# Reordered moments, attention and last layer, and one part of the first step issued by ACT's queue, in a four-layer graph network on eight cores

## The chip, the cores and the metric

The kernel runs on all eight cores of one Trainium2 chip. Each core has a matrix engine (TensorE, PE in the profile; its weight loads are PEld), VectorE (DVE), ScalarE (ACT), GpSimd (POOL) and SyncE (SP), which here only issues transfers. The engines run their own instruction streams in order and wait for each other by semaphores. The metric is the device time in microseconds of the slowest core, as the median of several runs.

## The reference

The input is x, 128 graphs of 64 nodes with 128 features, and adj, a 64 x 64 matrix for each. Four layers follow each other, each as layernorm(x + layer(x, adj)):

- Layer 0, two rounds: for all pairs (i, j) of nodes, relu(h_i Wi + h_j Wj + b1) goes through a second matrix, is weighted by adj_ij and summed over j, and added to h.
- Layer 1, attention: scores relu(pre_i + pre_j) . a2 for all pairs, masked where adj is 0, softmax over j, and relu(h_self + weights . h_nb).
- Layer 2: for all pairs, y = relu(hi_i + hj_j + b1) W2 + b2, a layernorm over the features of y, and the sum over j weighted by adj.
- Layer 3: relu(A_norm x W + b) with a symmetrically normalised adj.

## The kernel before

Each core has 16 graphs, as 8 units of two. The work is written out by hand as five instruction streams, with semaphores for every hand-over.

**Near steps.** Layer 0 is 16 steps (two rounds of 8 units), and the second half of layer 2 is 8 more, steps 16 to 23. A step projects a unit, splits the projection into three bfloat16 parts (`near_split`, on POOL; of step 0 on DVE), lays these out in a tile `spread` by small transfers (`near_flatten`: two transfers for a part), and then works on 8 tiles: PE spreads one into PSUM (line 410), DVE forms the maximum (line 608), PE sums four tiles at a time with windows made of adj (line 457). In the middle of a run of steps, the ring (`near_ring`), one of the 8 tiles goes by ACT and POOL, and three PSUM banks are used; in the last two steps DVE makes all tiles, in two banks. After a step ACT copies its sums (line 559), POOL adds them up (`near_select`), PE and ACT turn them, and POOL makes a base (`near_base`, in the tile `f_sums`) and adds the result to x (`near_join`, line 681). Then DVE makes the moments of the new x for the layernorm: statistics of a unit (`near_stats`, line 616), the aggregate of a group (`norm_var`, line 768), the root on ACT (`norm_std`, line 773), the reciprocal and the shift on DVE (`norm_rstd`, lines 779 and 781).

**First step.** SP issues the first two parts of step 0's spread, POOL the third. PE's first spread waits for all three.

**Attention (layer 1).** Two halves of four units. In each, 16 tiles of pairs are made: 10 or 11 by DVE (line 876), the others by POOL (line 888) and rectified by ACT (line 893). PE scores them in the order of positions 0 to 15 (line 905); `POOL_POS` says which positions are POOL's. POOL's two buffers come free when the score of the form before the last is made. Between the positions stand the projections of the next half or layer, the transposes of the neighbours' features (`l1_neighbours_pe`, line 336, copied by ACT in line 1006), the turn of the softmax weights and the combination. ACT's exponential and its roots need different function tables, which load by themselves (ACT_TABLE_LOAD).

**Layer 2.** 32 tiles. DVE forms one (line 1057), and DVE (line 1063, the tiles in `CLIPPED_BY_DVE`) or ACT (line 1075) rectifies it; PE multiplies its two halves (line 1092), ACT squares them (line 1099), PE sums the squares (line 1111). The last two scores of layer 1 stand behind the products of tiles 1 and 2.

**Last layer.** Three groups of units (4, 2, 2). For each: ACT stages (line 1152), PE gathers (1170), ACT copies (1177), PE multiplies (1184), DVE scales (1193), takes the maximum and adds (`l3_take`, 1203) with statistics (1207), then moments, and half of the results by DVE (1212), half by ACT (1218); SP writes each group out. All groups use the same two banks, so a gather waits for the copy of the group before. The end of DVE's order:

```python
            near_select_dve(v, NEAR - 1)
            norm_rstd(v, 2, 1)
            l3_scale(v, 0)
            near_join_dve(v, NEAR - 1)
            near_stats(v, NEAR - 2)
            near_stats(v, NEAR - 1)
            norm_var(v, 2, 2)
            l3_take(v, 0)
            norm_rstd(v, 2, 2)
```

## Time and profile before

| what | value |
|---|---|
| median of 3 runs | 478.3 us (477.75 to 479.01) |
| the profiled execution | 478.75 us |
| its span on core 7, the slowest | 475.9 us |
| spans of the eight cores | 472.6 to 475.9 us |
| PE, DVE, ACT, POOL busy on core 7 | 429.3, 386.8, 263.9, 229.1 us |

The span runs from the first to the last instruction of a core; the time of the execution is a little longer. A busy share over the whole span says little here, since each stage has its own limit. "Idle before" in a timeline is the time for which an engine stood before an instruction, and the arrow names what ended it.

### The profile page before, as it was taken

What the parts mean: (1) busy time and instruction counts of PE and PEld (TensorE: products, weight loads), DVE (VectorE), ACT (ScalarE), POOL (GpSimd) and SP (SyncE); (2) the same over time, 40 slices, a digit from 0 to 9 for tenths busy, and PEclk for the clock granted to TensorE, in tenths of its full rate; (3) what the DMA queues carried; (4) which work ended last, traced back from release to release, by engine and by line L of the source; (5) the groups of instructions that cost most, each with busy time, mean ns of one, the idle gap of its engine ahead of it and who ended that gap; (6) DMA issues with size and microseconds to landing.
All of it is one profiled execution on the core that took longest, in us unless ns stands there. A gap on an engine that the chain in (4) does not pass through costs nothing.

```text
span 475.9 us, 7181 instructions; the slowest of 8 cores (472.6 to 475.9 us)
## 1 busy us (share of the span) xinstructions
PE 429.3 (90%) x2578; PEld 156.7 (33%) x2578; DVE 386.8 (81%) x394; ACT 263.9 (55%) x473; POOL 229.1 (48%) x317
## 2 busy tenths in 40 slices
PE   3789999999979799788999899999999998998882
PEld 2233333333322242223233333333333233332331
DVE  5899999999998988879799461887544489998886
ACT  3157665555643367677586486677666633453323
POOL 2678888888962778890041000001033015798451
PEclk9999999999999799799999999999999999999995
DMA  3740000000000000000000000000000000000001
GB/s 101 210 121 12 15 11 12 15 10 17 11 9 1 1 1 1 1 0 1 0 1 0 0 1 1 1 1 0 0 3 12 3 10 10 9 12 14 1 1 44
DMA packets 12489, 8.05 MB, mean 17 GB/s; under 512 B 10272, under 2 KB 11296, under 8 KB 12456
## 3 DMA queue, kind: packets, MB, share of 16 engines
q1 hardware_dynamic: 11672, 6.20, 5.0%
q0 software_dynamic: 352, 1.08, 0.7%
q8 instruction: 20, 0.33, 0.3%
q10 hardware_dynamic: 432, 0.33, 0.3%
q14 instruction: 13, 0.11, 0.1%
HBM read 4.72 MB, written 0.52 MB: 11 GB/s over the span
## 4 chain that ended last, share of the span: by engine, by line
PE 62%; POOL 11%; DVE 10%; ACT 7%; issue 5%; DMA 3%; SPq 1%; POOLq 0%; ACTq 0%; DVEq 0%
PE wide L1092 21%; PE sums_b L457 12%; DVE pairs L608 5%; PE wide L410 5%; PE sums_b L1111 3%; PE side L1111 3%; POOL pool_tile L888 3%; PE side L410 2%; POOL pool_tile L432 2%; DMA spread<-parts 2%; PE sums_b L905 2%; PE side L905 2%; ACT pool_tile L1099 2%; PE misc L376 1%; DVE pairs L876 1%
## 5 line engine op out<-in xcount | busy, mean ns | idle before, releaser
L608 DVE TENSOR_TENSOR pairs<-wide,c_neg 128x1024 f32<-128x1024 f32 x130 | 153.9, 1215 | 7.6 <-PE wide L410 6.3
L1092 PE MATMUL wide<-pairs,w 128*128 128x512 f32 x256 | 121.3, 608 | 1.3 <-ACT pairs L1075 1.3
L457 PE MATMUL sums_b<-pairs,windows 128*32 128x512 f32 x768 | 102.3, 605 | 0.9 <-DVE pairs L608 0.7
L1057 DVE TENSOR_TENSOR pairs<-p,q 128x2048 f32<-128x2048 f32 (+1 forms) x33 | 73.5, 2245 | 34.6 <-PE wide L1092 24.6
L1099 ACT ACTIVATE pool_tile<-wide,cols 128x1024 f32<-128x1024 f32 x64 | 71.0, 1114 | 39.6 <-PE wide L1092 39.0
L608 DVE TENSOR_TENSOR pairs<-side,c_neg 128x1024 f32<-128x1024 f32 x46 | 56.1, 1219 | 17.5 <-PE side L410 17.3
L1092 PEld LDWEIGHTS wide<-pairs,w 128*128 128x128 f32 x256 | 45.0, 189 | 69.4 <-issue 64.1
L410 PE MATMUL wide<-spread,sel 64*128 64x512 bf16 x280 | 52.1, 391 | 8.0 <-DVE pairs L608 7.2
L559 ACT ACTIVATE r_sb<-sums_b,block_of 128x128 f32<-128x128 f32 x92 | 26.2, 368 | 40.6 <-PE sums_b L457 40.6
L432 POOL TENSOR_TENSOR pool_tile<-pool_tile,c_pos 128x1024 f32<-128x1024 f32 x16 | 37.9, 2368 | 15.3 <-ACT pool_tile L422 15.3
L876 DVE TENSOR_TENSOR pairs<-p,wide 128x2048 f32<-128x2048 f32 x19 | 42.3, 2278 | 1.0 <-ACT wide L846 1.0
L888 POOL TENSOR_TENSOR pool_tile<-p,q 128x2048 f32<-128x2048 f32 x11 | 39.7, 3622 | 6.0 <-PE side L905 5.1
L1134 POOL TENSOR_TENSOR weights<-inv_rows,adj_rows 128x512 f32<-128x512 f32 x2 | 2.6, 1288 | 79.8 <-DVE inv_rows L1128 79.8
L641 POOL TENSOR_TENSOR a_full<-a_sb,rows 128x128 f32<-128x128 f32 x23 | 14.4, 625 | 54.3 <-ACT a_sb L533 54.2
L1075 ACT ACTIVATE pairs<-pairs 128x2048 f32<-128x2048 f32 x16 | 30.4, 1902 | 1.2 <-DVE pairs L1057 1.2
L566 ACT COPY rt_sb<-misc 128x128 f32<-128x128 f32 x24 | 6.3, 264 | 43.7 <-PE misc L474 43.7
L410 PEld LDWEIGHTS wide<-spread,sel 64*128 64x128 bf16 x280 | 12.4, 94 | 54.1 <-DVE pairs L608 37.0
L653 POOL TENSOR_TENSOR r_half<-r_sb 128x256 f32<-128x256 f32 x23 | 16.8, 729 | 23.2 <-issue 21.9
L457 PEld LDWEIGHTS sums_b<-pairs,windows 128*32 128x32 f32 x768 | 15.6, 108 | 32.9 <-issue 24.5
L410 PE MATMUL side<-spread,sel 64*128 64x512 bf16 x104 | 20.5, 392 | 5.7 <-DMA spread<-parts 3.8
L893 ACT ACTIVATE pool_tile<-pool_tile 128x2048 f32<-128x2048 f32 x11 | 21.0, 1908 | 3.5 <-POOL pool_tile L888 3.5
L1063 DVE TENSOR_SCALAR pairs<-pairs 128x2048 f32<-128x2048 f32 x15 | 20.4, 1363 | 0.5
(199 smaller groups left out, 577.5 us busy)
## 6 DMA issues: line engine op xcount, KB each, us to landing
spread<-parts SPq DMA_DIRECT2D x142, 16.0 KB
w<-in_mats SPq DMA_DIRECT2D x1, 768.0 KB, 11.3
rows<-in_row_pack SPq DMA_DIRECT2D x1, 640.0 KB, 7.8
adj_rows<-in_adj_rows_d POOLq DMA_DIRECT2D x1, 512.0 KB, 5.2
adj_loops<-in_adj_diag POOLq DMA_DIRECT2D x1, 512.0 KB, 5.8
x<-in_x_nodes SPq DMA_DIRECT2D x1, 512.0 KB, 9.0
x_t<-in_x_feats SPq DMA_DIRECT2D x1, 384.0 KB, 7.1
adj_blocks<-in_adj_cross SPq DMA_DIRECT2D x1, 320.0 KB, 6.7
```

The source lines that it names most:

```text
L410: m = nc.tensor.matmul(near_bank(n)[:, h * CH:(h + 1) * CH], sel[of_half, b, :], spread[of_half, s % 2, k * CH:(k + 1) * CH], start=True, ...
L432: nc.gpsimd.tensor_tensor(at, at, c_pos[:, s % 4].unsqueeze(2).to_broadcast([P, 2, 4, D]), ALU.add) \
L457: m = nc.tensor.matmul(near_sums[32 * q:32 * q + 32, :], windows[:, s % 4, q, 32 * k:32 * k + 32], pairs[:, pairs_slot(s, k), at * CH:(at ...
L559: m = nc.scalar.activation(r_sb[:, e, :], near_sums[:, e * D:(e + 1) * D], ACT.Copy, scale=block_of[:, e:e + 1])
L608: nc.vector.tensor_tensor(pairs[:, pairs_slot(s, k), b * 2 * CH:(b + 1) * 2 * CH].rearrange("p (h i d) -> p h i d", h=2, d=D), near_bank(n ...
L876: nc.vector.tensor_tensor(tile_out(forms[:, form_slot("l1", g, n), :]), a, c, ALU.max).then_inc(l1["formed"], 1)
L888: nc.gpsimd.tensor_tensor(tile_out(pool_tile[:, m % 2, :]), a, c, ALU.subtract).then_inc(l1["pooled"], 1)
L1057: nc.vector.tensor_tensor(out_of[:, rows_of], a[:, rows_of], c[:, rows_of], ALU.add) \
L1075: nc.scalar.activation(slot, slot, ACT.Relu).then_inc(l2["relued"], 1)
L1092: m = nc.tensor.matmul(wide[h][:, c * CH:(c + 1) * CH], w[:, W2C, :], forms[:, form_slot("l2", tile), (2 * h + c) * CH:(2 * h + c + 1) * C ...
L1099: nc.scalar.activation(squares[:, tile % 2, h, :], wide[h][:, :], ACT.Square, bias=cols[:, C_B2C:C_B2C + 1]) \
L1111: m = nc.tensor.matmul(scores[g][32 * q:32 * q + 32, :], window_mean[:, 31 - t:63 - t], squares[:, tile % 2, q // 2, (q % 2) * CH:(q % 2 + ...
```

## The change

Seven things, in the order of the program:

- ACT's queue issues the middle part of step 0's spread (two transfers), after its copies for step 0; SP issues only the first part. On ACT the window copies of steps 0 to 2 stand before the copy of x_t for step 2.
- Moments: the statistics of the unit at the end of a ring and the aggregate of its group move behind the first two forms of the next step; ACT's root moves behind the copies of the sums.
- `f_sums` has two sets, so that POOL makes the base of the last unit of a run before the join of the one before.
- Attention: the neighbours' transposes of the first half move from position 5 of the first half to behind position 0 of the second, those of the second half from position 12 to position 6, and the turn, the next projections and one POOL position move ahead by one or two; `hn` has a second tile, `s_t`. A root of a constant, `sqrt_of_one`, stands behind `copy_blocks`. Score 13 goes behind the first product of layer 2.
- Tile 1 of layer 2 is rectified by DVE and not by ACT, and the halves of tile 0 are rectified on both sides of ACT's last rectification of layer 1.
- Last layer: the third group has banks and slots of its own; POOL makes DVE's results of the first two groups.
- DVE's order at the end: statistics earlier, the reciprocal of the last staging ahead of the first take.

```diff
-POOL_POS = ((4, 6, 9, 12, 14), (1, 3, 6, 8, 11, 13))
+POOL_POS = ((4, 6, 9, 12, 14), (1, 3, 6, 7, 11, 13))
-CLIPPED_BY_DVE = tuple(range(2, NG * TILES, 2))
+CLIPPED_BY_DVE = (1,) + tuple(range(2, NG * TILES, 2))
-        f_sums = sb("f_sums", [P, 3, D])
+        f_sums = sb("f_sums", [P, 2, 3, D])
+        hn_of = (hn, s_t)
+        sqrt_of_one = sb("sqrt_of_one", [P, 1])
@@ near_stats_by
-            first, last_ring = (NEAR_L0, NEAR - 3) if l2b(s) else (NU, NEAR_L0 - 3)
-            if near_ring(s):
-                at = s - 3 if k == 0 and near_ring(s - 1) else s - 2 if (s, k) == (last_ring, 3) else -1
+            first = NEAR_L0 if l2b(s) else NU
+            if k == 0 and near_ring(s - 1):
+                at = s - 3
             else:
-                at = s - 2 if k == 2 else -1
+                at = s - 2 if k == 2 and not near_ring(s) else -1
@@ near_base
-            after(g_eng, near["x_new"], s)
+            after(g_eng, near["x_new"], s - 1)
@@ near_sp
-            for part in range(PARTS if s > 0 else PARTS - 1):
+            for part in range(PARTS) if s > 0 else (0,):
@@ l2_square
+            if tile == 0:
+                act.wait_ge(l1["scored"], scored_after(1, LATE_POS[0] - 1))
@@ l3_gather (copy, output, scale and take alike)
-            after(pe, l3["gathered_out"], g)
+            if g == 1:
+                pe.wait_ge(l3["gathered_out"], 1)
+            bank = wide[0] if g == 2 else sums_a
@@ new
+        def l3_result_pool(g_eng, g):
+            g_eng.wait_ge(norm_ready[3][g], 1)
+            for u in L3_GROUPS[g][::2]:
+                nc.gpsimd.tensor_scalar(y[:, u, :], x[:, u, :], node[:, u, RSTD:RSTD + 1], node[:, u, SHIFT:SHIFT + 1],
+                                        ALU.mult, ALU.add).then_inc(l3["y_pool"], 1)
@@ POOL, at the end of a run (both runs alike)
-            near_finish(g_eng, NEAR_L0 - 2)
+            near_base(g_eng, NEAR_L0 - 2)
             near_base(g_eng, NEAR_L0 - 1)
+            near_join(g_eng, nc.gpsimd, NEAR_L0 - 2)
@@ DVE
-                    if (s, k) == (NU + GU + 1, 3):
+                    if (s, k) == (NU + GU + 2, 0):
                         norm_var(v, 0, 0)
...
             norm_rstd(v, 2, 1)
+            near_stats(v, NEAR - 2)
             l3_scale(v, 0)
             near_join_dve(v, NEAR - 1)
-            near_stats(v, NEAR - 2)
             near_stats(v, NEAR - 1)
             norm_var(v, 2, 2)
+            norm_rstd(v, 2, 2)
             l3_take(v, 0)
-            norm_rstd(v, 2, 2)
...
@@ ACT
             near_copy_ac(act, 0)
+            act.wait_ge(spread_zero, 1)
+            near_flatten(act, 0, 1, flat[0])
             near_copy_ac(act, 1)
-            near_copy_xt(act, 2)
             for s in range(3):
                 near_window(act, s)
+            near_copy_xt(act, 2)
...
             l1_relu(act, 0, 4)
-            l1_neighbours_act(act, 0)
             l1_copy_c(act, 1)
             l1_exp(act, 0)
             l1_relu(act, 1, 0)
+            l1_neighbours_act(act, 0)
             l1_relu(act, 1, 1)
             copy_blocks(act, l1, 0, misc)
+            nc.scalar.activation(sqrt_of_one[:, :], ones[:, :], ACT.Sqrt).then_inc(table_in, 1)
...
+            l1_neighbours_act(act, 1)
+            l2_relu_half(act, 0)
             l1_relu(act, 1, 5)
-            l2_relu(act, 0)
-            l1_neighbours_act(act, 1)
+            l2_relu_half(act, 1)
             for tile in range(NG * TILES):
                 l2_square(act, tile, 0)
-                if tile == 0:
-                    l2_relu(act, 1)
@@ PE
-            for pos in range(LATE_POS[0]):
+            for pos in range(LATE_POS[0] - 1):
                 l1_score(pe, 1, pos)
-                if pos == 2:
+                if pos == 0:
+                    l1_neighbours_pe(pe, 0)
+                if pos == 1:
                     pe.wait_ge(l1["c_out"], 2)
                     turn_weights(pe, l1, 0, misc)
                 if pos == 3:
                     l1_combine(pe, 0, wide[0][:, 0:CH])
-                if pos == 8:
+                if pos == 6:
+                    l1_neighbours_pe(pe, 1)
                     l2_lin_pe(pe, 0, 0)
-                if pos == 9:
+                if pos == 7:
                     l2_lin_pe(pe, 0, 1)
                     l2_lin_pe(pe, 0, 2)
-                if pos == 12:
-                    l1_neighbours_pe(pe, 1)
             for tile in range(NG * TILES):
                 l2_product(pe, tile, 0)
                 if tile > 0:
                     l2_mean(pe, tile - 1)
+                else:
+                    l1_score(pe, 1, LATE_POS[0] - 1)
```

## Rows read from the trace of the kernel before

**Rows 1.** The page, its first line.

```profile
span 475.9 us, 7181 instructions; the slowest of 8 cores (472.6 to 475.9 us)
```

**Rows 2.** Busy time by stretch: us, busy and instructions by engine, granted clock, DMA.

```profile
80.00:120.00 40.00, 40.00 (x303) 14.58 (x301) 38.74 (x36) 22.74 (x61) 34.41 (x55) 1.00 0.06 14
...
158.40:162.00 3.60, 1.09 (x12) 0.18 (x12) 3.60 (x3) 1.14 (x4) 3.34 (x6) 0.97 0.01 2
162.00:166.00 4.00, 4.00 (x18) 1.73 (x22) 4.00 (x3) 0.58 (x2) 4.00 (x2) 0.50 0.00 0
...
189.70:193.80 4.10, 0.04 (x4) 0.00 (x0) 4.03 (x5) 3.29 (x3) 4.10 (x2) 0.84 0.00 0
193.80:196.00 2.20, 2.15 (x12) 0.59 (x16) 2.17 (x3) 1.80 (x2) 1.50 (x3) 0.50 0.00 0
...
207.50:209.40 1.90, 0.00 (x1) 0.00 (x1) 1.90 (x2) 1.65 (x4) 1.90 (x1) 1.00 0.00 0
...
436.40:438.40 2.00, 0.05 (x2) 0.00 (x0) 1.81 (x7) 0.30 (x1) 1.76 (x4) 1.00 0.13 29
```

**Rows 3.** Timeline of the first 13 us: start, us, engine, line, operation.

```profile
9.57 1.10 SPq L746 DMA_DIRECT2D spread<-parts  x2
...
9.65 1.48 POOL L746 DMA_DIRECT2D spread<-parts  x2 [8.83 <-DVE parts L647]
11.23 0.46 POOL L641 TENSOR_TENSOR a_full<-a_sb,rows 128x128 f32<-128x128 f32 x1
...
12.79 0.61 PE L410 MATMUL side<-spread,sel 64*128 64x512 bf16 x2 [3.82 <-DMA spread<-parts]
```

**Rows 4.** Timeline at the end of the first ring, 133 to 142 us.

```profile
133.90 0.29 DVE L616 BATCH_NORM_STATS2 halves<-x 128x6 f32<-128x128 f32 x1 [0.56 <-POOL x L681]
...
134.52 4.59 DVE L608 TENSOR_TENSOR pairs<-wide,c_neg 128x1024 f32<-128x1024 f32 x4
...
139.43 1.65 ACT L794 ACTIVATE xs<-x,node 128x128 f32<-128x128 f32 x4 [0.91 <-DVE node L781]
...
141.22 0.63 PE L803 MATMUL side<-ident,xs 128*128 128x128 f32 x4 [1.33 <-ACT xs L794]
```

**Rows 5.** Timeline at the end of the second ring, DVE.

```profile
436.55 0.29 DVE L616 BATCH_NORM_STATS2 halves<-x 128x6 f32<-128x128 f32 x1 [1.32 <-POOL x L681]
```

**Rows 6.** The page's costliest groups: count, busy us, mean ns.

```profile
L888 POOL TENSOR_TENSOR pool_tile<-p,q 128x2048 f32<-128x2048 f32 x11 | 39.7, 3622 | 6.0 <-PE side L905 5.1
...
L893 ACT ACTIVATE pool_tile<-pool_tile 128x2048 f32<-128x2048 f32 x11 | 21.0, 1908 | 3.5 <-POOL pool_tile L888 3.5
```

**Rows 7.** Timeline of the attention, 172 to 224 us, several engines.

```profile
172.35 1.97 PE L336 MATMUL wide<-ident,hn 128*64 128x128 f32 x32
...
193.85 1.94 PE L905 MATMUL sums_b<-pool_tile,window_a 128*32 128x512 f32 x8 [4.11 <-ACT pool_tile L893]
...
200.05 3.62 POOL L888 TENSOR_TENSOR pool_tile<-p,q 128x2048 f32<-128x2048 f32 x1 [0.53 <-PE sums_b L905]
...
205.63 1.28 ACT L773 ACT_TABLE_LOAD   x1
206.93 0.26 ACT L773 ACTIVATE std<-wide,cols 128x4 f32<-128x4 f32 x1
...
209.43 0.63 PE L803 MATMUL side<-ident,xs 128*128 128x128 f32 x4 [1.93 <-ACT xs L794]
209.99 1.06 PE L905 MATMUL sums_b<-pairs,window_a 128*32 128x512 f32 x8
...
223.49 1.98 PE L1092 MATMUL wide<-pairs,w 128*128 128x512 f32 x4 [1.28 <-ACT pairs L1075]
```

**Rows 8.** Timeline of the tail, 463 to 474 us, DVE and ACT.

```profile
463.47 0.29 DVE L687 TENSOR_TENSOR x<-misc,f_sums 128x128 f32<-128x128 f32 x1 [0.57 <-POOL f_sums L700]
...
466.51 0.88 ACT L1152 ACTIVATE xs<-x,node 128x128 f32<-128x128 f32 x2 [1.48 <-DVE node L787]
...
473.21 0.49 ACT L1218 ACTIVATE x<-x,node 128x128 f32<-128x128 f32 x1 [0.16 <-DVE node L781]
```

**Rows 9.** DVE's clips of line 1063: ns at minimum, median and maximum.

```profile
L1063 DVE TENSOR_SCALAR pairs<-pairs x15: 1226/1227/3275, 223.1 to 359.5; 128x2048 f32<-128x2048 f32 x15
```

More of the change, by code:

```diff
@@ L673, in near_total @@
         def near_total(s):
-            return f_sums[:, 0 if l2b(s) else 2, :]
+            return f_sums[:, s % 2, 0 if l2b(s) else 2, :]
         def near_join(eng, ops, s):
@@ L691, in near_base @@
             before = sum(near_sums_of(k) for k in range(s))
-            scaled, biased, base = (f_sums[:, k, :] for k in range(3))
-            after(g_eng, near["x_new"], s)
+            scaled, biased, base = (f_sums[:, s % 2, k, :] for k in range(3))
+            after(g_eng, near["x_new"], s - 1)
             def scale(dst, row, value):
@@ L1067, in l2_relu, with l2_relu_half @@
             slot = forms[:, form_slot("l2", tile), :]
-            if tile == 0:
-                act.wait_ge(l2["formed"], 1)
-                nc.scalar.activation(slot[:, 0:2 * CH], slot[:, 0:2 * CH], ACT.Relu).then_inc(l2["relued"], 1)
-                act.wait_ge(l2["formed"], 2)
-                nc.scalar.activation(slot[:, 2 * CH:4 * CH], slot[:, 2 * CH:4 * CH], ACT.Relu).then_inc(l2["relued"], 1)
-            else:
-                act.wait_ge(l2["formed"], tile + 2)
-                nc.scalar.activation(slot, slot, ACT.Relu).then_inc(l2["relued"], 1)
+            act.wait_ge(l2["formed"], tile + 2)
+            nc.scalar.activation(slot, slot, ACT.Relu).then_inc(l2["relued"], 1)
+        def l2_relu_half(act, h):
+            half = forms[:, form_slot("l2", 0), 2 * h * CH:2 * (h + 1) * CH]
+            act.wait_ge(l2["formed"], h + 1)
+            nc.scalar.activation(half, half, ACT.Relu).then_inc(l2["relued"], 1)
         def l2_product(pe, tile, h):
@@ L1159, in l3_stage_pool, with l3_at @@
                                         node[:, u, SHIFT:SHIFT + 1], ALU.mult, ALU.add).then_inc(l3["xs_in"], 1)
+        def l3_at(g):
+            return 2 if g == 2 else 0
         def l3_gather(pe, g):
@@ L1174, in l3_copy @@
             act.wait_ge(l3["gathered"], g + 1)
-            after(act, l3["o_filled"], g)
-            width = P * len(L3_GROUPS[g])
-            nc.scalar.copy(s_t[:, 0:width], sums_a[:, 0:width]).then_inc(l3["gathered_out"], 1)
+            if g == 1:
+                act.wait_ge(l3["o_filled"], 1)
+            width, at = P * len(L3_GROUPS[g]), P * l3_at(g)
+            bank = wide[0] if g == 2 else sums_a
+            nc.scalar.copy(s_t[:, at:at + width], bank[:, 0:width]).then_inc(l3["gathered_out"], 1)
         def l3_output(pe, g):
@@ L1181, in l3_output @@
             pe.wait_ge(l2["sum_out"], NG)
-            after(pe, l3["o_sum"], L3_GROUPS[g].start)
+            if g == 1:
+                pe.wait_ge(l3["o_sum"], L3_GROUPS[g].start)
+            bank = wide[1] if g == 2 else proj
             for n in range(len(L3_GROUPS[g])):
-                m = nc.tensor.matmul(proj[:, n * D:(n + 1) * D], s_t[:, n * P:(n + 1) * P], w[:, L3T, :],
+                at = l3_at(g) + n
+                m = nc.tensor.matmul(bank[:, n * D:(n + 1) * D], s_t[:, at * P:(at + 1) * P], w[:, L3T, :],
                                      start=True, stop=True)
@@ L1190, in l3_scale @@
             v.wait_ge(l3["o_filled"], g + 1)
-            after(v, l3["x_new"], g)
+            if g == 1:
+                v.wait_ge(l3["x_new"], 1)
+            bank = wide[1] if g == 2 else proj
             for n, u in enumerate(L3_GROUPS[g]):
-                nc.vector.scalar_tensor_tensor(out=agg[:, n, :], in0=proj[:, n * D:(n + 1) * D],
+                nc.vector.scalar_tensor_tensor(out=agg[:, l3_at(g) + n, :], in0=bank[:, n * D:(n + 1) * D],
                                                scalar=node[:, u, DINV:DINV + 1], in1=rows[:, R_L3B, :],
@@ L1266, in _ @@
                 near_sp(sp, s)
-            for g, of_group in enumerate(L3_GROUPS):
-                sp.wait_ge(l3["y_dve"], of_group.stop // 2)
-                sp.wait_ge(l3["y_act"], of_group.stop // 2)
+            for g in range(len(L3_GROUPS)):
+                if g == 2:
+                    sp.wait_ge(l3["y_dve"], 1)
+                else:
+                    sp.wait_ge(l3["y_pool"], 2 + g)
+                sp.wait_ge(l3["y_act"], 2 + g)
                 sp.dma_start(out[:, norm_group(3, g), :], y[:, norm_group(3, g), :]).then_inc(out_done, 16)
@@ L1672, in _ @@
                     l2_mean(pe, tile - 1)
+                else:
+                    l1_score(pe, 1, LATE_POS[0] - 1)
                 if tile >= NG * TILES - 3:
```

40 lines of the change are left out of this document (17 added, 23 removed).

## The prediction, made before the result was known

> **What bounds the kernel now.** I read the spans of the cores first, then busy time by stage, then the chain that ended last, and then the timeline engine by engine wherever the chain leaves TensorE (PE). The profiled execution took 478.75 us: core 7's span of 475.9 us [rows 1] and 2.85 us around it. Against the median of the runs, 478.3, it is 0.45 us long; the sum below is made against 478.75.
>
> In the ring of near steps PE is busy the whole time (40.00 of 40 us) [rows 2]. Nothing that touches other engines there can move the end. What can move it are the places where PE stands: the start, where it waits for the first spread until 12.79 [rows 3]; two ends of a ring, where VectorE (DVE) waits for a sum of GpSimd (POOL) [rows 4, 5]; the attention of layer 1, from about 157 to 229 us, where POOL forms, ScalarE (ACT) and PE wait for each other in turn [rows 6, 7]; and the tail [rows 8]. In the attention there is a second loss: after 189.7 PE stands for 4.1 us and then works at a granted clock of 0.50, the 1.2 GHz level, where eight matmuls of 512 columns take 1.94 us and not 1.06 [rows 2, 7]. I follow these five places, each with the work that is left.
>
> **First step.** SP issues the middle part at 9.57 and 10.13 (1.10 us) [rows 3]; ACT's queue could do it from about 8.75, when DVE has made it. But PE waits for all three parts, and POOL issues the low part from 9.65 to 11.13 [rows 3]: its second DMA starts at 10.48 and lands 2.2 us later, at 12.66. That part is not moved. SP gains 1.10 us and then waits anyway for the split of step 1, which POOL starts at 11.23 [rows 3]. ACT gets two issues, 1.10 us, ahead of its copies for step 1, which so begin near 9.85 and not 9.02; POOL needs the first result at 11.23, about 1.1 us later than it would be ready (10.15), and this is the cover. Worked out: 0. The x_t copy goes behind three window copies (0.71 us) and is wanted at 15.3, so 0 too. With the cover gone the cost is what ACT's issues last over 2.2 us.
>
> **Moments.** At the end of the first ring DVE waits 0.56 us for the sum, then makes statistics (0.29) and their aggregate, and starts the next form 0.62 later, at 134.52 [rows 4], whose spread PE finished at 132.98. The change puts two forms ahead of both. The work stays, the 0.56 goes. The root on ACT now stands behind the copies of the last sums; by my count these end at 137.3, the root at 137.5, and DVE asks for it at 138.4, so it is not the last wait. The staging on ACT (139.43) and the transposes for which PE waits 1.33 us (141.22) [rows 4] come 0.6 us earlier: **0.6**. If the margin of 0.9 were gone, the 0.6 would be gone with it. At the second ring's end the wait is 1.32 us [rows 5], as POOL's sum has two more steps there. With two forms ahead, the sum (ready at 436.53) comes before DVE asks (437.6); the third form begins at 441.2 and not 442.43: **1.25**.
>
> **Attention.** I walk it with the durations of one: a PE group of eight matmuls 1.0 in a row (1.06 alone) [rows 7], a POOL form 3.62, an ACT rectification 1.91 [rows 6]. DVE's forms are ready earlier than any of these asks, as DVE fills four slots ahead.
> (a) The 1.97 us of neighbour matmuls leave position 5 of the first half [rows 7]. Position 6 then waits for ACT's rectification at 173.1, and the layer's next projections for staging and a copy on ACT; what is left of the 1.97 at the end of the first half is 0.6.
> (b) In the second half these matmuls go behind position 0, into the 4.11 us for which PE waits on ACT [rows 7]. PE now stands some 2.2 us there. Gaps of 1.9 and 2.0 us elsewhere left the clock at 1.00 [rows 2], so I take full clock: position 1 ends 1.05 us after ACT's rectification (193.2 with the 0.6), at 194.25, and POOL's third form starts at 194.9 behind its weighting, the fourth straight after it at 198.5 where it was 200.05 [rows 7]. The rectification of that one ends at 204.05 and not 205.6.
> (c) The Sqrt table load of 1.28 us at 205.63 stands in the chain ahead of the root [rows 7]. Moved ahead, it falls into ACT's idle time before the third form is ready (from 196.9, that form ends at 198.5) and is hidden. The root begins at 204.05 and not 206.93, the transposes at 206.6 and not 209.43 [rows 7]: 2.85, the 0.6 included.
> (d) From there to the second half of product tile 1 and to tile 2 it took 209.43 to 229.31. Now 1.9 us of neighbours (behind position 6, before the transposes) and the 1.28 us wait for ACT's rectification of tile 1 [rows 7] are out, two score groups of 1.0 more stand behind the transposes, and 0.3 is lost between copies: about 0.9 shorter. DVE gets the clip of tile 1 (1.23) [rows 9]; it is done near 217.2, PE asks at 219.8. Product tile 2 starts 2.85 + 0.9 = **3.75** us earlier, of which 0.6 is (a). The pool tile at position 7 belongs here: POOL's last form waits for that score at 208.3, when POOL comes free; at position 8 it would wait until 211.3. Behind tile 2 PE has 1.91 us per half tile in front of it, and the gain is carried to the second ring.
>
> The page "ScalarE: Activation LUTs" of the Trainium skill (What ACT_TABLE_LOAD costs) gives a switch of set 1283 ns of load and 1380 ns of drain. The row has the same load, but the root begins 0.02 us behind it [rows 7], so the measured price of the switch is 1.3; by the page the removed piece, and the sum, would be 1.36 us larger.
>
> **POOL order and last layer.** With two sets of sums POOL makes the base of the last unit while it waits for ACT. At the first end that gives POOL 0.4 us, which position 4 hides. In the tail DVE waited 0.57 us for the base at 463.47 [rows 8]; now PE's output (463.10) is the last to come: the join at 463.15, one set of statistics instead of two behind it (0.24 less), so the aggregate is 0.55 earlier. The reciprocal now stands ahead of the 1.5 us take of the first four units, and ACT's second staging starts at 465.0 and not 466.51 [rows 8]. The last group has banks of its own, and its gather, copy and output follow by 1.5 us. DVE becomes the bound: from 464.95 its takes, scales, statistics, aggregates and reciprocals sum to 6.4 us, without the 0.60 + 0.35 us of results that POOL now makes, and the last reciprocal ends at 471.35, ACT's last result at 472.05 against 473.70 [rows 8]: **1.65**. The nearest rows bound POOL beside DVE: a DVE clip takes 1.227 us at the median and 3.275 once, beside a POOL operation [rows 9]. Two such meetings of short operations (0.44) would cost up to 0.9; I take 0.
>
> The Trainium skill's page "SBUF — State Buffer" (Who interferes with whom) says that a DVE instruction with two inputs in SBUF and a GpSimd one that reads it exclude each other. The stretched clip agrees with a lock; by that rule the take of the first four units may wait for POOL's staging, 0.5 us, and the sum would be 6.75.
>
> **Sum.** 0.6 + 1.25 + 3.75 + 1.65 = 7.25 us off 478.75: 471.5. From the median 478.3 it would be 471.05. I forecast **471.5**.
>
> **Rivals.**
> *The clock falls in the gap at position 0.* For it: between 158.4 and 162 PE worked 1.09 of 3.6 us, in pieces, and had 0.50 afterwards [rows 2]; the new gap is broken up in the same way, and the slowest of eight cores counts. Then position 1 ends at 195.2, the groups up to position 3 take 1.95 each, POOL's fourth form starts at 199.95: 1.45 lost, **473.0**. The page "TensorE: Matmul & The Clock Gate" (Loop structure matters more than you think) warns of such waits between bursts; the 0.50 after 193.8 agrees.
> *Two of the short terms come to nothing*, because the root behind the copies is late (0.6 + 1.25, if it comes 0.9 late) or DVE meets POOL in the tail (0.9): 472.4 to **474.3**. Against: the margins above.
> *The attention gives back what it gains*: the rectifications bound POOL and PE wherever PE is faster, as in (a), and only the table load (1.3) and the 1.28 of tile 1 are left of 3.75: **472.7**; with the second rival 474.6.
> *The middle part lands late, and the kernel is slower.* ACT's second DMA issues at about 9.3. At POOL's 2.2 us it lands at 11.5. If it took longer than 10.6 us it would land after 19.9, 7.25 later than now, and eat the whole gain; the slowest DMA of this trace landed 11.3 us after its issue (the big weights): 20.6, **479.5**. Against: at 9.3 little else moves, and POOL's sister part is quick.
> *Nothing changes*, because each wait is only replaced: 478.
>
> **How the numbers follow.** Forecast 0.47 (470.2 to 472.4), clock 0.25, two short terms 0.09, attention 0.12, middle part late 0.03, nothing 0.02, and 0.02 for a gain beyond 8.6. A measurement of this kernel tells 0.3% (1.4 us) from no change. So faster 0.94, same 0.03, slower 0.03. The range 469.9 to 474.4 holds the forecast, the clock, most of the other two faster cases.
>
> **What would show it.** Right: PE's first spread at 12.8 still; no DVE wait for POOL's sum at the two ring ends, and the staging behind them 0.6 and 1.2 earlier; neighbour matmuls in the gap at position 0 and a granted clock of 1.00 behind it; a table load before 200 and none ahead of the root; no PE wait for ACT before product tile 1; the join in the tail waiting for PE. Wrong: a granted clock of 0.50 at position 1, DVE waiting for the root, or new ACT waits between 196 and 215.

## The result, and the profile after

The changed kernel takes 471.99 us (median of 5 runs, 471.38 to 473.52), against 478.3: 6.3 us less by the medians. The ratio of the means is 0.9872, 95% interval 0.9851 to 0.9892, or 6.1 us less (5.2 to 7.1). A few executions of the runs below fell into a slower state, in which the cores of one die show a lower granted clock, and are left out of all times and ratios. The forecast was 471.5 in a range of 469.9 to 474.4. The profiled execution took 472.28 us. Its slowest core is core 4, and all rows of after are of that core unless another is named. Line numbers are those of the kernel that a row comes from; they differ by a few between the kernels.

The page's first line, as [rows 1]:

```profile
span 470.4 us, 7182 instructions; the slowest of 8 cores (466.0 to 470.4 us)
```

One core's rows mix two things: what the new order saves, and where the clock happens to fall on that core. I therefore read the start of the same instructions on all eight cores of both kernels. The table gives the smallest, median and largest of the eight, worked out from the timelines, in us.

| stretch | before | after |
|---|---|---|
| A: end of DVE's last split to PE's first spread | 3.64 / 3.77 / 3.94 | 3.60 / 3.77 / 3.87 |
| B: to the transposes at the end of the first ring | 128.21 / 128.25 / 128.43 | 127.73 / 127.86 / 128.37 |
| C: to the first score | 18.55 / 18.55 / 18.56 | 18.55 / 18.55 / 21.72 |
| D: to the transposes in the attention | 47.43 / 47.79 / 49.65 | 45.02 / 45.15 / 46.70 |
| E: to the mean behind the first half of product tile 2 | 21.79 / 21.80 / 23.44 | 20.25 / 20.26 / 20.26 |
| F: to the last layer's first gather | 215.79 / 215.84 / 215.91 | 214.48 / 214.52 / 214.56 |
| G: to ACT's last result | 26.65 / 26.66 / 26.67 | 25.14 / 25.15 / 25.16 |
| H: to the end of the span | 2.17 / 2.22 / 2.31 | 3.00 / 3.07 / 3.75 |

The smallest value of a stretch is that of a core whose clock did not fall in it, but for D before: at 186 to 200 us the granted clock is 0.88 or 0.76 there on all eight cores, so a part of what D gives is the clock (how much, the section on the clock shows). By the smallest values B gives 0.48, D 2.41, E 1.54, F 1.31, G 1.51, and H takes back 0.85 (by the medians): 6.4 us. The large values in C, D and E are falls of the clock. Before, they cost the slowest core (7) 2.2 us in D; after, they cost core 4 3.2 us in C.

**First step**, timeline, for [rows 3]:

```profile
8.40 1.68 ACTq L744 DMA_DIRECT2D spread<-parts  x2
...
9.28 1.48 POOL L744 DMA_DIRECT2D spread<-parts  x2 [8.46 <-DVE parts L649]
...
12.38 0.61 PE L412 MATMUL side<-spread,sel 64*128 64x512 bf16 x2 [3.50 <-DMA spread<-parts]
```

PE still waits for POOL's part, whose second transfer lands at 12.24. ACT's two issues last 1.68 us here, and not the 1.10 that SP's did; that still fits into the cover of 2.2 us. That PE starts 0.4 us earlier here is the arrival of the loads, as stretch A shows.

**End of the first and of the second ring**, timelines, for [rows 4] and [rows 5]:

```profile
135.50 0.28 DVE L618 BATCH_NORM_STATS2 halves<-x 128x6 f32<-128x128 f32 x1
...
138.96 1.65 ACT L792 ACTIVATE xs<-x,node 128x128 f32<-128x128 f32 x4 [1.52 <-DVE node L779]
...
140.75 0.63 PE L801 MATMUL side<-ident,xs 128*128 128x128 f32 x4 [1.69 <-ACT xs L792]
...
141.63 1.64 PE L459 MATMUL sums_b<-pairs,windows 128*32 128x512 f32 x8
```

```profile
434.14 0.28 DVE L618 BATCH_NORM_STATS2 halves<-x 128x6 f32<-128x128 f32 x1
```

Neither statistics row has a wait left (0.56 and 1.32 before). But PE's wait ahead of the transposes has grown from 1.33 to 1.69 us, and the eight matmuls behind it take 1.64 us and not 1.06. The windows view shows why; its columns are those of [rows 2], the granted clock third from the end:

```profile
140.00:150.00 10.00, 9.25 (x37) 3.26 (x38) 5.47 (x7) 2.15 (x5) 0.43 (x1) 0.66 0.01 2
162.00:166.00 4.00, 2.40 (x19) 0.66 (x20) 4.00 (x4) 0.29 (x2) 3.56 (x3) 1.00 0.00 0
190.00:194.00 4.00, 2.01 (x36) 1.73 (x32) 3.93 (x5) 3.19 (x3) 4.00 (x2) 1.00 0.00 0
194.00:196.50 2.50, 1.56 (x12) 0.58 (x12) 2.46 (x3) 2.50 (x3) 2.21 (x3) 1.00 0.00 0
```

The fall at 162 is gone on this core, and there is a new one at 140 to 150.

**Attention**, timeline, for [rows 7]:

```profile
190.04 1.97 PE L338 MATMUL wide<-ident,hn 128*64 128x128 f32 x32
...
194.22 1.07 PE L901 MATMUL sums_b<-pool_tile,window_a 128*32 128x512 f32 x8 [2.21 <-ACT pool_tile L889]
...
195.82 7.20 POOL L884 TENSOR_TENSOR pool_tile<-p,q 128x2048 f32<-128x2048 f32 x2
...
197.61 1.28 ACT L1546 ACT_TABLE_LOAD   x1
...
204.99 0.26 ACT L771 ACTIVATE std<-wide,cols 128x4 f32<-128x4 f32 x1
...
207.49 0.63 PE L801 MATMUL side<-ident,xs 128*128 128x128 f32 x4 [1.24 <-ACT xs L792]
...
210.96 2.78 PE L901 MATMUL sums_b<-pairs,window_a 128*32 128x512 f32 x24
213.56 1.04 PE L901 MATMUL sums_b<-pool_tile,window_a 128*32 128x512 f32 x8
...
218.30 3.70 PE L1087 MATMUL wide<-pairs,w 128*128 128x512 f32 x8
...
225.84 1.99 PE L1087 MATMUL wide<-pairs,w 128*128 128x512 f32 x4
```

The neighbours stand in the gap, position 1 has the full clock, POOL makes two forms back to back, the table is loaded before 200, and PE waits for nothing ahead of product tile 1 (the second half of the row at 218.30) and tile 2 (225.84).

**Tail**, timeline, for [rows 8]:

```profile
458.39 0.29 DVE L689 TENSOR_TENSOR x<-misc,f_sums 128x128 f32<-128x128 f32 x1
...
460.12 1.38 POOL L1155 TENSOR_SCALAR xs<-x,node 128x128 f32<-128x128 f32 x2 [2.37 <-DVE node L779]
...
460.34 0.88 ACT L1149 ACTIVATE xs<-x,node 128x128 f32<-128x128 f32 x2 [0.46 <-DVE node L785]
...
464.99 2.78 SPq L1289 DMA_DIRECT2D out<-x  x3
...
466.32 1.05 ACT L1234 ACTIVATE x<-x,node 128x128 f32<-128x128 f32 x2
```

The join (458.39) waits for POOL no more. It does not wait for PE either, which the prediction gave as a sign: PE's output is done at 458.28, and DVE is at its scale until then. The last result ends at 467.37, 6.33 us earlier. The span, however, ends 3.0 us behind it and not 2.2.

### The profile page after: what moved, and what is told of

The parts are those of the page before. It is cut to its first block, busy times and chain, and to the rows that moved or that the text cites. A ratio compares the mean times of both kernels' runs of the same rounds, so it can differ in the third digit from the quotient of the medians.

```text
span 470.4 us, 7182 instructions; the slowest of 8 cores (466.0 to 470.4 us)
## 1 busy us (share of the span) xinstructions
PE 427.7 (91%) x2578; PEld 156.4 (33%) x2578; DVE 387.9 (82%) x392; ACT 261.8 (56%) x473; POOL 230.8 (49%) x320
## 4 chain that ended last, share of the span: by engine, by line
PE 63%; DVE 13%; POOL 8%; ACT 5%; issue 5%; DMA 3%; SPq 1%; ACTq 0%; POOLq 0%; DVEq 0%
PE wide L1087 22%; PE sums_b L459 13%; DVE pairs L610 6%; PE wide L412 6%; PE sums_b L1108 3%; PE side L1108 3%; POOL pool_tile L884 3%; DVE pairs L872 2%; PE side L412 2%; DMA spread<-parts 2%; PE sums_b L901 2%; POOL pool_tile L434 2%; PE misc L378 2%; PE side L806 1%; ACT pool_tile L1096 1%
## 5 line engine op out<-in xcount | busy, mean ns | idle before, releaser
L459 PE MATMUL sums_b<-pairs,windows 128*32 128x512 f32 x768 | 104.1, 615 | 0.7 <-DVE pairs L610 0.7
L1065 ACT ACTIVATE pairs<-pairs 128x2048 f32<-128x2048 f32 x15 | 28.5, 1902 | 2.6 <-DVE pairs L1053 2.6
L1059 DVE TENSOR_SCALAR pairs<-pairs 128x2048 f32<-128x2048 f32 x16 | 21.7, 1355 | 0.6
```

Of the source, the lines that this page charges most:

```text
L459: m = nc.tensor.matmul(near_sums[32 * q:32 * q + 32, :], windows[:, s % 4, q, 32 * k:32 * k + 32], pairs[:, pairs_slot(s, k), at * CH:(at ...
L1065: nc.scalar.activation(slot, slot, ACT.Relu).then_inc(l2["relued"], 1)
```

## The experiments

### The four parts, each alone in the kernel before

First step:

```diff
-            for part in range(PARTS if s > 0 else PARTS - 1):
+            for part in range(PARTS) if s > 0 else (0,):
+            act.wait_ge(spread_zero, 1)
+            near_flatten(act, 0, 1, flat[0])
```

(with the copy of x_t for step 2 behind the window copies)

> The kernel before with the first step's part alone: the middle part and two window copies on ACT's queue ahead of x_t. Theory of the prediction: PE still waits for POOL's low part, 0 us, 478.3 (ratio 0.998 to 1.002). Rival, the part is worth something by itself: the first spread of step 0 starts 0.4 us earlier (12.4, as in the changed kernel) and the 0.4 stays to the end, ratio 0.999 or less; step 2's spread, for which PE waits at 31.25 in both traces, would then start at 30.85. If the 0.4 is lost, that spread starts at 31.25 again.

Measured: 479.04 us, ratio 1.0022 (1.0012 to 1.0031): 1 us slower. Stretch A is as before (3.75 at the median), and so are the smallest values of B to G, so the forecast of the cover holds. H is 2.90 to 3.30 us and not 2.17 to 2.31, on all eight cores. The loss stands behind the last result, where neither theory looked.

Moments:

```diff
-                    if (s, k) == (NU + GU + 1, 3):
+                    if (s, k) == (NU + GU + 2, 0):
                         norm_var(v, 0, 0)
```

(with the statistics, the root on ACT and the same at the second ring)

> The kernel before with the order of the moments alone: two forms ahead of statistics and aggregate at both ends of a ring, the root on ACT behind the copies of the sums. Theory of the prediction: 0.6 at the first end and 1.25 at the second, 476.5 (ratio 0.996). Rival, the clock: with DVE's forms no longer waiting, PE's work before and behind its wait for the staging (about 139 to 141) is broken up, the granted clock falls at 140 to 150 on several cores, as on cores 4 and 5 of the changed kernel (0.66 and 0.83), and the first end costs up to 2.7 us there: those cores gain nothing or lose 1, ratio 0.998 to 1.004, and the trace shows fewer falls at 157 to 169 on the same cores.

Measured: 476.86 us, 0.9976 (0.9962 to 0.9990). B is 127.78 and F 214.50 at the median: 0.47 and 1.34 us less than before. No core's clock fell at 140 to 150, so the rival falls. In time the part is worth 1.1 us (0.5 to 1.8), just short of the 1.85 forecast; B and F together give 1.81, and the slowest core (2) has lost 2.1 to the clock in D (49.55 against 47.43 at the least).

Attention:

```diff
+                if pos == 0:
+                    l1_neighbours_pe(pe, 0)
+            nc.scalar.activation(sqrt_of_one[:, :], ones[:, :], ACT.Sqrt).then_inc(table_in, 1)
```

(with all other lines of the attention)

> The kernel before with the order of the attention alone: neighbour matmuls behind position 0 and 6, the Sqrt table loaded ahead, tile 1 clipped by DVE, position 13 behind the first product. Theory of the prediction: 3.75 us, 474.55 (ratio 0.992), product tile 2 at 225.55 and no clock fall at 190 to 200 on the slowest core. Rival, the attention gives back what it gains: 1.3 and 1.28 alone, 475.7 (ratio 0.9945). Rival, the clock falls in the gap at position 0: 476.05 (0.9953) on cores that show less than 0.9 at 190 to 200.

Measured: 473.91 us, 0.9922 (0.9908 to 0.9935): 3.7 us, as forecast. At 190 to 200 the clock does fall on three cores (1, 2 and 3): D is 45.02 at the least and 47.05 at the most.

POOL's order and the last layer:

```diff
-            near_finish(g_eng, NEAR - 2)
+            near_base(g_eng, NEAR - 2)
             near_base(g_eng, NEAR - 1)
+            near_join(g_eng, nc.gpsimd, NEAR - 2)
```

(with the banks, the results by POOL and DVE's order of the tail)

> The kernel before with POOL's order (bases ahead of the join, two sets of sums) and the last layer alone, the moments at their old places but for the one set of statistics that the new tail needs ahead of its first scale. Theory of the prediction: 1.65 us at ACT's last result, all of it at the end, 476.65 (ratio 0.9966). Rival, the last transfers give part back: the wait from the last result to the end of the last transfer grows by the 0.8 us by which it differs between the two traces (2.2 before, 3.0 after), 0.85 us are left, 477.45 (ratio 0.998). POOL's first staging of two units, 0.87 and 0.88 us each before, takes about 1.4 if it meets DVE's take.

Measured: 477.05 us, 0.9979 (0.9967 to 0.9990). The time gives 1.0 us (0.5 to 1.6), nearer to the rival's 0.85 than to the 1.65. The rows decide: G is 25.14 to 25.16 on all cores, 1.51 less, and H is 2.2 as before, so the last transfers give nothing back here. The rival falls; what lengthens H belongs to the first step's part. Core 2, the slowest, has again lost 2 us or more to the clock in D (49.67, against 47.01 at the least).

The four ratios multiply to 0.990, and the whole change has 0.9872 (0.9851 to 0.9892); the intervals of the four are too wide to call the difference real.

### What stands behind the last result

Only kernels with the first step's part have the long H (one of them, without the small root, has it short; see below). The view of the DMA queues over the last microseconds (packets, MB, share of 16 engines) gives, for the kernel before from 472 us and for the changed kernel from 467 us:

```profile
q1 hardware_dynamic: 288, 0.26, 19.5%
```

```profile
q1 hardware_dynamic: 288, 0.26, 23.1%
q14 instruction: 1, 0.01, 1.4%
```

One packet of an instruction queue falls among the last two output transfers: 1.4% of 16 engines over 3.4 us is 0.76 us of one DMA engine; on the other cores the packet takes 0.37 to 1.35 us. Before, no such packet falls into these microseconds. Over the whole span all eight cores have 13 such packets in the kernel before and 14 in both kernels with the part. The two transfers that ACT now issues, with the wait ahead of them, are three instructions more (700 and not 697 in ACT's trace). To test this I made ACT's stream 12 instructions longer still, where ACT is idle:

```diff
             nc.scalar.copy(std[:, 0, 0:1], ones[:, :]).then_inc(table_in, 1)
+            for _ in range(24):
+                act.wait_ge(built, 1)
             near_copy_ac(act, 0)
```

> The changed kernel with 24 more waits of ACT on a semaphore that has long come, at ACT's start, where it stands idle until about 6 us: 12 instructions more in ACT's stream, and no other work. What is disputed is why the span ends 3.0 to 3.2 us behind ACT's last result in the two kernels with the first step's part and 2.2 to 2.3 us in the four without it. Theory A, instruction fetch: ACT's 14th instruction packet falls among the last two output transfers and holds one DMA engine; with 12 instructions more it is asked for ahead of the outputs, the slowest output lands 2.0 to 2.2 us after its issue and not 2.5 to 3.3, the span ends 2.2 us behind the last result, and the time is 0.85 us shorter: 471.1, ratio 0.9855. Theory B, it is ACT's two DMAs or SP's two fewer that shift the queues: the 3.1 us stay, ratio 0.987.

Measured: H is 2.17 to 2.40 us on all eight cores (median 2.24), and the time 471.26 us, 0.9866 (0.9842 to 0.9889). The last packet is now found between 455 and 460 us, ahead of the outputs. The view of the output's transfers gives their times to land for the changed kernel and for this one:

```profile
DMA to landing us min/median/max: 1.7/2.1/2.5
```

```profile
DMA to landing us min/median/max: 1.7/1.7/2.1
```

More instructions made the end 0.83 us earlier, so it is where ACT's fetch falls that counts, and theory B is out. The gain in the time alone would not have shown it.

All kernels of this document sort by the number of ACT's instructions in the trace. The last column but one is the start of the instruction packet against the end of ACT's last result, the last one is H, each from the smallest to the largest of all cores, in us.

| ACT's instructions | kernels | packet | H |
|---|---|---|---|
| 696 to 699 | before; moments, attention, last layer alone; changed without the small root (699); before with matmuls of constants | 3.2 to 4.1 behind | 2.2 to 2.6 |
| 700 | first step alone; changed; changed with matmuls of constants, with SP's low part, with position 5 | 1.05 to 1.6 behind | 2.9 to 3.75 |
| 712 | changed with 24 waits; combined; combined and shifted | 6.9 to 7.1 ahead | 2.2 to 2.4 |

In the kernels of the middle row the output's last packet ends 0.34 to 0.47 us behind the instruction packet on every core, whether this took 0.3 or 1.35 us. In those of the first row the output is done 2 us or more before the instruction packet ends. The Trainium skill's page "Runtime: NRT & Kernel Launch" (Instruction fetch mechanics) says that a sequencer fetches its next block by a DMA queue of its own while it executes, at a cost that is mostly hidden. The rows agree with the queue; here it cost 0.8 us, as it met the last transfers.

### The attention's steps

```diff
-            nc.scalar.activation(sqrt_of_one[:, :], ones[:, :], ACT.Sqrt).then_inc(table_in, 1)
```

> The changed kernel without the small Sqrt ahead of the third rectification, so that the table load stands in front of the root again. Theory of the prediction: the load of 1.28 us is again in the chain from the rectification to the transposes: from the first score to these 46.3 us on an undisturbed core and not 45.0, product tile 2 1.3 later, 473.3, ratio 0.990. Rival, the load hides behind other work or the neighbours' matmuls (1.97 us) cover it on PE: less than 0.5 us, ratio 0.988.

Measured: 472.24 us, 0.9891 (0.9875 to 0.9908). D is 46.32 at the least, 1.30 more than with it. Timeline of ACT and PE, core 5:

```profile
200.70 1.28 ACT L771 ACT_TABLE_LOAD   x1
...
201.99 0.26 ACT L771 ACTIVATE std<-wide,cols 128x4 f32<-128x4 f32 x1
...
204.50 0.63 PE L801 MATMUL side<-ident,xs 128*128 128x128 f32 x4 [2.54 <-ACT xs L792]
```

The load is back ahead of the root, which begins 0.01 us behind it. The price of the switch is the load and no more, as forecast. The time is less than forecast (473.3): 0.25 us above the changed kernel by the medians, 0.9 by the ratios. The run gains at the end what the table leaves: with this one instruction of ACT fewer H is 2.21 at the median and not 3.07, though all transfers of the first step's part are still there. That is a second case against theory B.

```diff
-                if pos == 0:
-                    l1_neighbours_pe(pe, 0)
...
                 if pos == 5:
                     pe.wait_ge(l1["c_out"], 1)
+                    l1_neighbours_pe(pe, 0)
```

> The changed kernel with the first group's neighbour matmuls (1.97 us) back behind position 5 of the first half; ACT's copy of them stays where the change put it. Theory of the prediction, parts (a) and (b): the end of the first half comes 0.6 later, and the gap of 4.1 us at position 0 is empty again, so the granted clock falls at 190 to 200 on nearly all cores as before and position 1 and the following work cost up to 1.45 more: from the first score to the transposes 45.6 to 47.1 on cores with a full clock until then (45.0 without this edit), 472.8 to 474, ratio 0.9885 to 0.991. Rival, ACT's rectifications set the pace on both sides and the neighbours are hidden at position 5 as well: 45.0 to 45.3, ratio 0.987.

Measured: 473.14 us, 0.9893 (0.9875 to 0.9912). D is 46.14 at the least and 48.31 at the most, and the granted clock at 186 to 200 is 0.76 or 0.88 on all eight cores. Timeline of PE, core 0:

```profile
193.52 1.93 PE L901 MATMUL sums_b<-pool_tile,window_a 128*32 128x512 f32 x8 [4.11 <-ACT pool_tile L889]
```

The gap of [rows 7] is back to the hundredth, and the half clock behind it. The theory's range for the time holds and the rival's D (45.0 to 45.3) does not. The 48.31 is core 0, whose clock had fallen at 155 to 170 already (0.77); the theory's range for D was for cores with a full clock until then.

### The clock

In the changed kernel the granted clock falls on five of the eight cores between 138 and 200 us (cores 1, 3 and 7 show 1.00 throughout). To see what that costs I filled PE's gaps with matmuls of constants:

```diff
+        def warm(pe, bank, cols):
+            src = x0_t[:, 0:4, :].rearrange("p u d -> p (u d)")
+            nc.tensor.matmul(bank[:, 0:cols], w[:, WSELF, :], src[:, 0:cols], start=True, stop=True)
...
                 l1_score(pe, 0, pos)
+                if pos == 0:
+                    warm(pe, wide[1], 3 * P)
```

> The changed kernel with six matmuls of constants that nobody reads, in places where PE stands: one of 512 columns (1.02 us) ahead of the first transposes of layer 1 (gap 1.69 us), one behind the last sums of the first ring (gap 1.39) and one of 384 columns behind score position 0 (gap 1.13), one of 512 and one of 256 behind the neighbours of position 0 in the second half (gap 2.2). Theory, the falls of the clock set the slowest core: the granted clock stays at 1.00 at 140 to 150, 157 to 169 and 190 to 200 on all eight cores, every core needs 45.0 us from the first score to the attention's transposes (45.0 to 46.7 without it) and none loses 1.5 to 2.9 at 140 to 150; the slowest core is about 2.5 us shorter: 469.5, ratio 0.9815. Rival, the gaps are not what the clock falls on, or the matmuls push the work behind them: falls remain on some cores and the time is 472, ratio 0.987, or up to 1 us longer.

Measured: 469.78 us, and four runs within 469.66 to 469.89; 0.9836 (0.9820 to 0.9852). The edit holds five such matmuls, not six. C is 18.57 to 18.59 and D 45.01 to 45.03 on all eight cores. Timeline of PE and windows of core 4:

```profile
156.59 1.12 PE L814 MATMUL wide<-x_t,w 128*128 128x512 f32 x2
158.05 1.06 PE L906 MATMUL side<-pairs,window_a 128*32 128x512 f32 x8 [0.33 <-DVE pairs L877]
```

```profile
138.00:150.00 12.00, 11.45 (x66) 3.59 (x65) 10.08 (x10) 5.63 (x14) 2.25 (x5) 1.00 0.01 1
155.00:170.00 15.00, 12.07 (x128) 4.40 (x128) 14.19 (x15) 7.00 (x14) 11.93 (x6) 1.00 0.01 2
186.00:200.00 14.00, 12.55 (x112) 5.81 (x110) 12.75 (x17) 11.11 (x11) 13.64 (x7) 1.00 0.01 1
```

Useless work made the kernel 2.2 us faster than the changed one (471.99) by the medians, 1.7 by the ratios, and its runs lie within 0.23 us where those of the changed kernel spread over 2.1. The falls thus cost the changed kernel about 2 us, somewhat less than the 2.5 of the theory. The same in the kernel before:

```diff
                 l1_score(pe, 1, pos)
+                if pos == 0:
+                    for cols in (CH, CH, CH, 2 * P):
+                        warm(pe, proj, cols)
```

(and the other two places as above)

> The kernel before, with matmuls of constants in the same three places: 512 columns ahead of the transposes, 512 and 384 behind the first ring and behind position 0, and 512 three times and 256 once in the gap of 4.11 us of the second half. Theory, the falls of the clock cost the slowest core of the kernel before about 2 us, as they did in the changed kernel: no fall left on any core, from the first score to the attention's transposes 47.4 or a little less on all cores (47.4 to 49.65 without), 476.0, ratio 0.9955; the change is then worth 6.2 us with the clock held as well as without. Rival, the change's own gain was in good part the clock (its gaps fall less often): before with matmuls comes to 474.5 or less, ratio 0.992, and the change is worth 4.7 with the clock held.

Measured: 477.83 us, 0.9985 (0.9973 to 0.9997). Both expectations missed. D is 46.98 to 46.99 on all cores, as the theory said, but E is now 21.79 to 24.73, with a median of 23.44. Timeline of PE, core 4:

```profile
207.23 1.09 PE L803 MATMUL side<-ident,xs 128*128 128x128 f32 x4 [2.70 <-ACT xs L794]
208.25 1.94 PE L910 MATMUL sums_b<-pairs,window_a 128*32 128x512 f32 x8
```

With the first gaps filled, the clock falls in the next, the wait for the table load, root and staging, on seven of eight cores. So the matmuls gain 0.45 us in D at the least and lose up to 2.9 in E. What the change is worth as a whole with the clock held on both sides is therefore not shown. For D it is: 46.98 against 45.02, 1.96 us for the order alone; the other 0.45 of the table's 2.41 is the half clock behind the gap of 4.11 us. In the changed kernel that wait is 1.24 us (1.93 before, [rows 7]), and E is free of falls on all eight cores.

### Better versions

```diff
-            for part in range(PARTS) if s > 0 else (0,):
+            for part in range(PARTS) if s > 0 else (0, 2):
...
-            near_flatten(g_eng, 0, PARTS - 1, flat_low)
```

> The changed kernel with the low part of the first step issued by SP behind the high part, and none by POOL. Theory of the prediction: PE's first spread waits for POOL's low part, which is issued 0.9 us behind DVE's last split and over 1.48 us; SP issues it in 1.1 us, at once, so the first spread comes 0.5 to 0.8 us earlier (core median 11.8, not 12.5), and since from that spread to the first transposes of layer 1 all eight cores need 127.8 us whatever the start, it stays: 471.35, ratio 0.986. Rival, the spread then waits for ACT's middle part or the transfers are slower on one queue: 12.5 still, ratio 0.987.

Measured: 471.59 us, 0.9878 (0.9858 to 0.9898). A is 3.42 at the median, 0.35 less, and not the 0.5 to 0.8 expected. SP is still busy with the high part when DVE's last split ends, and its second issue of the low part ends 1.7 to 1.8 us behind that split, where POOL's ended 2.1 behind: 0.33 to 0.43 us earlier, which is the gain. It is still the last issue on every core, 0.33 to 0.40 us behind ACT's (core 1: 9.97 and 9.60). That PE waits for it is argued from this, not shown. The first spread itself starts no earlier (12.55), since the loads came 0.45 later in this execution.

The matmuls of constants, the 24 waits and SP's low part together:

```diff
+                    warm(pe, wide[1], 3 * P)
...
+            for _ in range(24):
+                act.wait_ge(built, 1)
...
+            for part in range(PARTS) if s > 0 else (0, 2):
```

> The changed kernel with three of the edits tried so far: the six matmuls of constants in PE's gaps, the 24 waits at ACT's start that move its instruction packet ahead of the outputs, and the low part of the first step issued by SP. Theory, the three stand in different places and add: 469.8 measured with the matmuls alone, less 0.85 behind the last result (2.2 us and not 3.07 there), less 0.35 from DVE's last split to the first spread (3.42 and not 3.77): 468.6, ratio 0.981. Rival, the slowest core is set by when the loads arrive at its start, which differs by 2 us between executions, and hides the 0.35: 468.9, ratio 0.982.

Measured: 468.42 us (468.01 to 468.8), 0.9789 (0.9771 to 0.9806), the best of all: 3.6 us below the changed kernel. A is 3.37, D 45.03 and H 2.21. The three add, as the theory said.

The same with the layer's projections one k later:

```diff
-                    step = 4 * (s - NU - GU - 2) + k - 2
+                    step = 4 * (s - NU - GU - 2) + k - 3
```

> As the combined kernel, but the layer's five projections on PE at the end of the first ring come one k later, so that a spread and a sum (some 1.9 us) stand in the gap of 1.7 us ahead of the transposes, and no matmul of constants there. Theory, PE's order was all that made it stand: from the first spread to the first score 144.7 to 145.4 us and not 146.35, time 467.2 to 467.9, ratio 0.978 to 0.9795. Rival, what the projections feed (DVE's first forms of the attention, for which PE already waits 1.39 us behind the last sums) comes later by as much, or ACT's copies in order hold back the ring: 146.35 or more, 468.6 to 470, ratio 0.981 to 0.984.

Measured: 469.36 us, 0.9811 (0.9793 to 0.9828), slower than the combined kernel. B and C together are 147.1 and not 146.3. Timeline of PE, core 2:

```profile
150.79 1.07 PE L459 MATMUL sums_b<-pairs,windows 128*32 128x512 f32 x8 [1.58 <-ACT r_sb L561]
```

The gap ahead of the transposes has moved to where ACT, in its order, copies the sums of the ring only behind a projection. The rival was right.

## Why the prediction was right, and which of its steps were not

The time is right by 0.5 us, and the mechanism of each of the four parts was found in the rows. The sizes, step by step, from the table:

- **First step, "worked out: 0".** Right for what was argued (A 3.77 in both), and wrong for the time: the part costs 1 us alone, 0.9 of it in H. The step asked which queues and copies the two issues pass, and not that ACT's stream gets longer, which brought an instruction fetch into the last transfers. It is the one term that failed in its mechanism: put at 0, it measured about +0.85 us.
- **First ring, 0.6.** Measured 0.47; DVE did not wait for the root.
- **Second ring, 1.25.** Measured 1.32.
- **Attention, 3.75.** Measured 3.95 by the smallest values: D 2.41 for (a) to (c), where 2.85 was forecast, and E 1.54 for (d), where 0.9 was. From the first score to position 0 of the second half it takes 26.60 us on undisturbed cores and not 27.27: (a) is 0.67, forecast 0.6. (c) alone is 1.30, forecast 1.28. What is left is (b), forecast 0.95, and it is all clock: before, ACT's root comes 12.21 to 13.07 us behind position 1, and 12.06 with the clock held by matmuls of constants, so (b) is worth 0.15 to 1.0 us, by the core; on core 7, from which it was forecast, 1.0. (d) is the term with the largest error in size: in a row the score groups take 0.87 us from start to start (210.96 to 213.56 for three) and not the 1.0 of the prediction, and the 0.3 us between copies is not seen, as PE stands nowhere from the transposes to tile 2.
- **Tail, 1.65.** Measured 1.51. POOL's second staging took 1.38 us beside DVE's take, against 0.87 for its first. That agrees with the lock of which the Trainium skill's page "SBUF — State Buffer" (Who interferes with whom) tells; it lengthened POOL's work, which nothing waited for, and G shows no loss of the 0.5 us that was feared.

The terms sum to 7.25 again, by errors that cancel, and H takes 0.85 off: 6.4, inside the measured 5.2 to 7.1. That the time lands within 0.5 us is in part luck: the sum knew neither the 0.85 in H nor that each kernel's slowest core loses some 2 to 3 us to the clock, at different places, which nearly cancels between the two. The two profiled executions differ by 6.47, of which 0.97 lies outside the spans (2.85 us before, 1.88 after).

**The rival of the clock** named position 0. There it holds for two of eight cores (0 and 6, 0.88 at 186 to 200) and not for the slowest. "I take full clock" was thus right for the core that set the time, and the reason given for it was not: a gap of 2.2 us is no safe gap, as the same program kept the clock on six cores and lost it on two. The kernel before shows as much on a core that was not read: on core 2 the clock falls behind the wait of 2.58 us ahead of the attention's transposes (E 23.44). What I missed is that the clock is a term of its own in both kernels. Before, core 7 lost 2.2 us at 162 to 169; after, core 4 lost 3.2 at 140 to 150, behind a PE wait that the change lengthened from 1.33 to 1.69. That the wait's length is the cause is not shown: with the moments alone the same wait left the clock at 1.00 on all eight cores. The Trainium skill's page "TensorE: Matmul & The Clock Gate" (Loop structure matters more than you think) warns of long waits between matmuls; the matmuls of constants, which took all falls away, agree.

**The other rivals** did not come: the root was not late, the attention did not give back its gain, and the middle part came in time.

## What to carry to other kernels

Where several cores run one program, compare the same stretch on all of them: its smallest value shows what an edit is worth, if the clock held on at least one of them, and the spread shows what the clock takes. In these kernels short gaps of TensorE that no real work could fill were worth filling with matmuls of constants (about 2 us), but in the kernel before, where a gap of 2.70 us stood right behind the filled ones, the fall moved there and little was gained (0.9985). Look at what the instruction queues fetch in the last microseconds: a few instructions more or less on one engine can put a fetch among the output transfers or take it out.

## What the runs showed of the hardware

- An instruction fetch of ACT that fell among the last two output transfers took 0.3 to 1.35 us, and the span ended 2.9 to 3.75 us behind ACT's last result and not 2.2 to 2.6, on every core of five kernels. One ACT instruction fewer (699 and not 700) or twelve more took it out of the way.
- The granted clock fell at different places on different cores in one execution of one program: at 138 to 150 on two cores, 155 to 170 on three and 186 to 200 on two. With matmuls of constants there, which cut the filled gaps to 0.55, 0.33, 0.29 and 0.73 us, it fell on none.
- A switch of ACT's function table cost the 1.28 us of its load and no more: the root began 0.01 us behind it, and D grew by 1.30.
- Between PE's first spread and its first transposes, 128 us later, the eight cores of the kernel before take the same time within 0.22 us, though their loads let them start between 11.40 and 13.23 us: a late load is carried to the end.
